# Squares on ScalarE and earlier token loads in a token norm, later weight products in a feed-forward norm

**Trace summary.** How to read it: one execution, slowest core, us unless ns; L and a number is a source line. 1 busy time by engine, 2 the same in 40 slices (tenths; PEclk the granted TensorE clock), 3 DMA queues, 4 the chain that set the end, 5 groups by cost and what they waited for, 6 DMA issues and landing times. The chain is left out here.

```text
span 4369.6 us, 105195 instructions
## 1 busy us (share of the span) xinstructions
PE 3607.3 (83%) x42910; PEld 1883.5 (43%) x42910; DVE 2433.1 (56%) x3169; ACT 1850.9 (42%) x3379; POOL 657.9 (15%) x845
## 2 busy tenths in 40 slices
PE   0489999999999999999996558999899987555554
PEld 0144444444444444444442236777655553233332
DVE  6356666566665665666652676555788875221221
ACT  0334445444454444454442324554455544233332
POOL 0101111111111111111100213122344430000000
PEclk9689999999999999999998769999999999555555
DMA  6422323233233332333310510000000000000000
GB/s 121 100 75 75 76 71 93 68 77 81 70 88 84 76 80 71 73 89 74 73 51 10 121 34 3 3 3 3 11 19 14 19 15 0 1 19 0 19 19 19
DMA packets 95256, 218.43 MB, mean 50 GB/s; under 512 B 38843, under 2 KB 47171, under 8 KB 94883
## 3 DMA queue, kind: packets, MB, share of 16 engines
q1 hardware_dynamic: 65379, 124.35, 12.2%
q0 software_dynamic: 29504, 88.48, 8.2%
HBM read 49.06 MB, written 25.37 MB: 17 GB/s over the span
## 5 line engine op out<-in xcount | busy, mean ns | idle before, releaser
L450 PE MATMUL ps<-conv_hi,cw_glu_hi 128*128 128x512 f16 x2048 | 779.7, 381 | 4.7 <-DVE conv_lo L681 4.7
L451 PE MATMUL ps<-conv_lo,cw_glu_hi 128*128 128x512 f16 x2048 | 777.5, 380 | 0.0
L452 PE MATMUL ps<-conv_hi,cw_glu_lo 128*128 128x512 f16 x2048 | 777.4, 380 | 0.0
L1870 PE MATMUL ps<-rn_yx,fw_vw 128*32 128x32 f32 x4096 | 331.4, 252 | 298.5 <-ACT rn_yx L1882 296.3
L691 DVE SCALAR_TENSOR_TENSOR conv_th<-ps,cw_bglu,conv_th 128x512 f32<-128x512 f32 x256 | 192.2, 751 | 432.1 <-PE ps L452 430.9
L379 POOL DMA_DIRECT2D conv_zb<-conv_zt x384 | 194.2, 512 | 1494.9 <-PE ps L435 876.4
L1870 PEld LDWEIGHTS ps<-rn_yx,fw_vw 128*32 128x32 f32 x4096 | 193.5, 141 | 436.5 <-ACT rn_yx L1882 434.1
L1882 ACT ACTIVATE rn_yx<-ps 64x32 f32<-64x32 f32 x1024 | 195.6, 191 | 432.7 <-PE ps L1870 432.7
L450 PEld LDWEIGHTS ps<-conv_hi,cw_glu_hi 128*128 128x128 f16 x2048 | 200.2, 98 | 344.3 <-DVE conv_sv L695 62.9
L435 PE MATMUL ps<-conv_zb,cw_toep 64*32 64x64 f32 x8192 | 286.4, 219 | 73.3 <-DMA conv_za<-conv_zt 64.3
L435 PEld LDWEIGHTS ps<-conv_zb,cw_toep 64*32 64x32 f32 x8192 | 245.8, 107 | 183.7 <-issue 183.7
(11 more groups left out here) (345 smaller groups left out, 6378.2 us busy)
## 6 DMA issues: line engine op xcount, KB each, us to landing
conv_za<-conv_zt SPq DMA_DIRECT2D x128, 264.0 KB, 4.4
conv_zb<-conv_zt POOLq DMA_DIRECT2D x128, 264.0 KB, 4.8
conv_za<-conv_zt SPq DMA_DIRECT2D x256, 131.9 KB, 5.4
conv_zb<-conv_zt POOLq DMA_DIRECT2D x256, 131.9 KB, 5.5
prep_xall<-in_x_dram SPq DMA_DIRECT2D x8, 1024.0 KB, 30.1
conv_xin<-in_x_dram SPq DMA_DIRECT2D x32, 256.0 KB, 3.5
conv_xo<-in_x_dram POOLq DMA_DIRECT2D x64, 128.0 KB, 2.7
conv_tokens<-conv_xo POOLq DMA_DIRECT2D x64, 128.0 KB, 2.4
```

What stands on the lines that cost most here:

```text
L450: pe.matmul(o, w.glu_hi[:, k, col], t.hi[:, par, k, tok], start=(k == 0), stop=False)
L451: pe.matmul(o, w.glu_hi[:, k, col], t.lo[:, par, k, tok], start=False, stop=False)
L452: mm = pe.matmul(o, w.glu_lo[:, k, col], t.hi[:, par, k, tok], start=False, stop=(k == CH - 1))
L1870: mm = pe.matmul(ps[k:k + Q, n % 8, 0:B], f.vw[:, k:k + Q], t.yx[:, n, :], start=True, stop=True)
```

**Old kernel.**

| what | value |
|---|---|
| median of 3 runs (lowest to highest) | 4364.31 us (4363.96 to 4368.05) |
| profiled execution: its time, its span | 4371.12 us, 4369.6 us |
| PE busy | 3607.3 us (83%) |
| DVE busy | 2433.1 us (56%) |
| ACT busy | 1850.9 us (42%) |
| POOL busy | 657.9 us (15%) |
| granted TensorE clock, mean | 0.89 |

**Task.**

```python
x = x + conv_layer(group_norm(x))
t = to_tokens(x)                          # 32 x 1024 tokens of 64 channels
t = t + attention(ln_t(t))                # starts with a layer norm of its own
t = t + ffn(ln_t(t))                      # W, batch norm, recurrence with V

def ln_t(v, eps=1e-05):
    m = jnp.mean(v, axis=-1, keepdims=True)
    s = jnp.var(v, axis=-1, keepdims=True)
    return (v - m) / jnp.sqrt(s + eps)

def ffn(x, W, V, gamma, beta):
    Wx = jnp.einsum('bti,hi->bth', x, W)  # then batch norm with gamma, beta
    # step: yt = sigmoid(wx_t + yt @ V.T), over 1024 positions
```

**Modification.** Three edits. The loads of the tokens move from token_norm into attn_prepare, where SyncE issues them after the weight loads and before the store of the tap row; their semaphores are made outside of both stages. The squares of token_norm move from GpSimd to ScalarE, whose program becomes pipeline(act, HB, [square, deviations]). In ffn_norm the products that turn W and V, and VectorE's copies of them, move from the start of the programs to just ahead of the first projection and the first statistics.

```diff
--- before.py
+++ after.py
@@ -782,7 +782,17 @@
         ql=([P, B, LM], F32), kl=([P, B, LM], F32), zt=([P, NM, LM], F32), av=([P, B, 2, C], F32)))
 
 
-def attn_prepare(nc, i, a, ps, tap_d):
+def load_tokens(sp, a, src_d, t_in):
+
+    for k, landed in enumerate(t_in):
+        n = HB // len(t_in)
+        for h in range(2):
+            b0 = HB * h + n * k
+            sp.dma_start(a.x[C * h:C * h + C, n * k:n * k + n, :],
+                         src_d[b0:b0 + n].rearrange("b c l -> c b l")).then_inc(landed, 16)
+
+
+def attn_prepare(nc, i, a, ps, tap_d, src_d, t_in):
 
     with ExitStack() as ctx:
         t = alloc(nc, ctx, "ap", dict(
@@ -800,6 +810,7 @@
                 sp.dma_start(t.wt[:, :], i.L1_attn_res_w.rearrange("h a t b -> t (h a b)")).then_inc(s.taps_in, 16)
 
 
+                load_tokens(sp, a, src_d, t_in)
                 sp.wait_ge(s.row, 1)
                 sp.dma_start(tap_d, t.rr[:, :]).then_inc(s.taps_row, 16)
                 sp.wait_ge(s.taps_row, 16)
@@ -894,13 +905,12 @@
                         dve.tensor_copy(a.taps[r, e, :, Q * q:Q * q + Q], rows[r, e, :, :])
 
 
-def token_norm(nc, a, ps, src_d, dst_d):
+def token_norm(nc, a, ps, dst_d, t_in):
 
     with ExitStack() as ctx:
         t = alloc(nc, ctx, "tn", dict(xc=([P, 2, L], F32), sq=([P, 2, L], F32), r1=([P, 2, L], F32), r2=([P, 2, L], F32),
                                       res=([P, 2, L], F32), eps2=([P, 1], F32)))
-        s = sems(nc, ctx, "tn", "t_in0 t_in1 t_in2 t_in3 mean xc sq var ln l2 r1 r2 res xt out0 out1 xh eps2")
-        t_in = [s.t_in0, s.t_in1, s.t_in2, s.t_in3]
+        s = sems(nc, ctx, "tn", "mean xc sq var ln l2 r1 r2 res xt out0 out1 xh eps2")
         out = [s.out0, s.out1]
         NL = len(t_in)
         NQ = HB // NL
@@ -910,12 +920,6 @@
         with nc.Block() as block:
             @block.sync
             def _(sp):
-                for k in range(NL):
-                    for h in range(2):
-                        b0 = HB * h + NQ * k
-                        sp.dma_start(a.x[C * h:C * h + C, NQ * k:NQ * k + NQ, :],
-                                     src_d[b0:b0 + NQ].rearrange("b c l -> c b l")).then_inc(t_in[k], 16)
-
                 def store(n, e):
                     sp.wait_ge(s.res, n + LEAD + 1)
                     for h in range(2):
@@ -946,6 +950,13 @@
                 act.preload_act_table_set("natural_log_exp_and_others")
                 act.wait_ge(s.eps2, 1)
                 act.sem_inc(s.l2, LEAD)
+                act.sem_inc(s.sq, LEAD)
+
+                def square(n, e):
+                    act.wait_ge(s.xc, n + LEAD + 1)
+                    if not isinstance(n, int) or n >= 2:
+                        act.wait_ge(s.var, n - 1)
+                    act.activation(t.sq[:, e, :], t.xc[:, e, :], ACT.Square).then_inc(s.sq, 1)
 
                 def deviations(n, e):
 
@@ -958,19 +969,11 @@
                     act.activation(t.r2[:, e, :], row(var[e]), ACT.Ln, scale=1.0 + EPS, bias=t.eps2[:, :]).then_inc(s.l2, 1)
                     act.wait_ge(s.l2, n + LEAD + 1)
                     act.activation(t.r2[:, e, :], t.r2[:, e, :], ACT.Exp, scale=-0.5).then_inc(s.r2, 1)
-                pipeline(act, HB, [deviations])
+                pipeline(act, HB, [square, deviations])
 
             @block.gpsimd
             def _(pool):
                 pool.memset(t.eps2[:, :], EPS * EPS).then_inc(s.eps2, 1)
-                pool.sem_inc(s.sq, LEAD)
-
-                def square(n, e):
-                    pool.wait_ge(s.xc, n + LEAD + 1)
-                    if not isinstance(n, int) or n >= 2:
-                        pool.wait_ge(s.var, n - 1)
-                    pool.tensor_tensor(t.sq[:, e, :], t.xc[:, e, :], t.xc[:, e, :], ALU.mult).then_inc(s.sq, 1)
-                pipeline(pool, HB, [square])
 
             @block.vector
             def _(dve):
@@ -1727,10 +1730,11 @@
             @block.tensor
             def _(pe):
 
-                pe.wait_ge(s.w_in, 16 * 7)
-                pe.matmul(wx[:, 0, 0:C], f.wdup[:, :, :].rearrange("p h n -> p (h n)"), a.ident[0:C, 0:C], start=True, stop=True)
-                pe.matmul(wx[0:C, 1, 0:C], f.v[:, :], a.ident[0:C, 0:C], start=True, stop=True).then_inc(s.prod, 1)
-                pe.wait_ge(s.wts, 1)
+                def weights():
+                    pe.wait_ge(s.w_in, 16 * 7)
+                    pe.matmul(wx[:, 0, 0:C], f.wdup[:, :, :].rearrange("p h n -> p (h n)"), a.ident[0:C, 0:C], start=True, stop=True)
+                    pe.matmul(wx[0:C, 1, 0:C], f.v[:, :], a.ident[0:C, 0:C], start=True, stop=True).then_inc(s.prod, 1)
+                    pe.wait_ge(s.wts, 1)
 
                 def means(n, e):
                     pe.wait_ge(s.xc, n + 1)
@@ -1746,6 +1750,8 @@
                     mm.then_inc(s.var, 1)
 
                 def project(n, e):
+                    if isinstance(n, int) and n == 0:
+                        weights()
                     pe.wait_ge(s.xn, n + LEAD + 1)
                     pe.wait_ge(s.st, n)
                     for k in range(2):
@@ -1775,15 +1781,6 @@
             def _(dve):
                 dve.sem_inc(s.xc, LEAD)
                 dve.sem_inc(s.xn, LEAD)
-                dve.wait_ge(s.prod, 1)
-                dve.wait_ge(s.pool, 1)
-                for h in range(2):
-                    r = slice(C * h, C * h + C)
-                    dve.tensor_copy(f.wt[r, r], wx[r, 0, 0:C])
-                    for g in range(2):
-                        dve.tensor_scalar(f.halfavg[r, C * g:C * g + C], a.ident[r, r], 0.5, None, ALU.mult)
-                dve.tensor_copy(f.vw[0:C, :], wx[0:C, 1, 0:C]).then_inc(s.wts, 1)
-
                 def center(n, e):
                     dve.wait_ge(s.mean, n + 1)
                     dve.wait_ge(s.xn, n + 1)
@@ -1793,7 +1790,19 @@
                     dve.wait_ge(s.rs, n + 1)
                     dve.tensor_tensor(item(f.xn, n), t.xc[:, e, :], t.rs[:, e, :], ALU.mult).then_inc(s.xn, 1)
 
+                def weights():
+                    dve.wait_ge(s.prod, 1)
+                    dve.wait_ge(s.pool, 1)
+                    for h in range(2):
+                        r = slice(C * h, C * h + C)
+                        dve.tensor_copy(f.wt[r, r], wx[r, 0, 0:C])
+                        for g in range(2):
+                            dve.tensor_scalar(f.halfavg[r, C * g:C * g + C], a.ident[r, r], 0.5, None, ALU.mult)
+                    dve.tensor_copy(f.vw[0:C, :], wx[0:C, 1, 0:C]).then_inc(s.wts, 1)
+
                 def statistics(n, e):
+                    if isinstance(n, int) and n == 0:
+                        weights()
                     dve.wait_ge(s.wx, n + 1)
                     for k in range(2):
                         o = f.stats[:, 2 * n + k, :] if isinstance(n, int) else f.stats[:, bass.ds(n * 2 + k, 1), :].squeeze(1)
@@ -1951,8 +1960,9 @@
             prepare(nc, i, w, bank, kp_d)
             conv(nc, i, w, bank, t_d)
         a = attn_weights(nc, ctx)
-        attn_prepare(nc, i, a, ps, tap_d)
-        token_norm(nc, a, ps, t_d, res_d)
+        t_in = list(sems(nc, ctx, "tok", "in0 in1 in2 in3"))
+        attn_prepare(nc, i, a, ps, tap_d, t_d, t_in)
+        token_norm(nc, a, ps, res_d, t_in)
         landmarks(nc, a, ps)
         attention(nc, a, ps, res_d)
         f = ffn_weights(nc, ctx)
```

**Effect.** The kernel now needs 0.99% more time.

The changed kernel took 4408.52 us (median of 4 runs, 4407.14 to 4410.97), the kernel before 4365.54 us in the same comparison: ratio 1.0099, 95% interval 1.0087 to 1.0111, so 43.0 us slower. The profiled execution took 4409.75 us (span 4408.2 us).

The account below looks back on a forecast made before the run. VectorE was taken to pace the token norm, a chain of small transfers the preparation ahead of it. Loads +26, squares +17 and feed-forward norm -4 gave +39 us: 4403 us, range 4380 to 4412.

Parts of the forecast that it names:

- The loads: Preparation: tap-row store behind eight token loads lands near 2439 instead of 2401.4, norm starts near 2453; 26 us lost.
- The 14.6 us from there to the norm: Preparation: time from the tap-row store's issue to the token norm's start, all of it dependent on that store.
- The 2.5 us allowed for a store of the token norm: Residual store behind the token loads: some 2.5 us allowed for itself, leaving about 40.5 us for the loads.
- The squares: Token norm: VectorE waits for ScalarE's square, Ln and Exp; 9.4 instead of 8.17 us per item, about +17 us.
- The feed-forward norm: Feed-forward norm: means begin 8.2 us earlier, first projection's wait for VectorE's copies gives back some 4; net -4 us.
- The way to a faster kernel: Small transfers pass token loads, loop runs at VectorE's 6.3 us per item; norm loses 30 us, near 4330; faster 0.06.

**Why the prediction was right.**

Forecast was 4403 us, 39 us more than before, with a range of 4380 to 4412; the time was 4408.5 us, 43.0 us more. The main cause of the slower time is two waits that the change makes: small dependent transfers stand behind eight token loads of 1 MB each, which made the way to the token norm's first means 26.6 us longer, and VectorE's normalize stands behind ScalarE's square of the next item, which made the token norm 19.2 us longer.

- **The loads, forecast +26 us: +26.6 us.** The prediction took it that the queue keeps order, so that the tap row's store, issued behind the loads, lands when they are through, and that everything between that store and the token norm hangs on it. In the changed kernel the store is issued 9.8 us later in the stage, as SyncE issues the loads first, and the reads of the tap row start 30.75 us after its issue instead of 1.2 us. The first means no longer wait 12.6 us for their tokens, and still they come 61.63 us after the preparation's start instead of 35.04. With the move of the loads alone the kernel took 4392.6 us against 4369.8. With the loads issued behind the small transfers instead of ahead, and all else as in the changed kernel, it took 4376.9 us against 4370.8, and the reads followed the store's issue after 1.2 us again.
- **That 26 us met 26.6 us so closely is partly luck.** From the first load's issue to the store's landing the forecast took 41 us and it was 42.7. The 14.6 us from there to the norm were counted from the store's issue and not from its landing; it was 13.3 us to the first means. The two errors nearly cancel. The 2.5 us allowed for a store of the token norm was taken from no row; in the changed kernel, with no load under way, such a store landed after 3.0 us.
- **Order in one queue was not the whole of it.** With the changed kernel's loads issued from ScalarE's queue the store's reads came 4.4 us after its issue, but these reads of 8 KB took 10.1 us instead of 1.7, and the first means came 39.85 us after the preparation's start. That kernel took 4390.3 us against 4369.8 before, only part of the way back. The prediction did not say this, and its number did not depend on it.
- **The squares, forecast +17 us: +19.2 us.** The mechanism was right: ScalarE's order is square of item n+1, then Ln and Exp of item n, and so VectorE centers and waits. It idles 50.5 us in 15 items (3.4 us each; before, 13.2 us in 8), where the forecast took 3.2 us from a row of the feed-forward norm, where VectorE waited 50.7 us in 16 items. The mis-sized term is the loop's pace, forecast 9.4 us per item and measured 9.65 us; before it was 8.17, with the one wait of 5.2 us for a store behind the loads in it. That wait goes with the loads: their move alone shortened the token norm from 138.2 to 134.8 us, so the squares on top of it cost 22.6 us. With the squares on ScalarE alone, the kernel before took 20.2 us more. With the changed kernel's squares put between the two roots, the same work took 7.03 us per item and the kernel 4378.5 us against 4369.8: the order costs, not the work. TensorE's granted clock in the token norm fell from 0.76 to 0.73 with the change, but the products do not set this pace, as ScalarE waited 0.4 us in all for the variances.
- **The feed-forward norm, forecast -4 us: -3.9 us.** The means begin 8.2 us earlier in the stage, and the first projection waits 6.38 us for VectorE's copies behind the second normalize; the stage went from 123.00 to 119.13 us. No run had this part alone, but the stage took 123.0 and 124.1 us in the two further runs that kept the old order, and 119.5 to 119.6 us in the three with the new.
- **The way to a faster kernel, forecast near 4330 us**, wanted the small transfers to pass the loads and the loop to run at VectorE's own pace. Neither happened in the changed kernel. The loop with the reordered squares came to 7.03 us per item, where the forecast had taken 6.3 us as VectorE's own pace; no run has this order and the loads behind the small transfers together.

The forecast difference of 39 us fell 4 us short of the measured 43.0: some 2 us of it is the token norm, and the rest is less than what the unchanged landmarks and attention differ among the further runs (984.7 to 991.8 us), so its cause stays open.

**What to carry to other kernels.**

Before a big load is issued earlier, look at what is issued behind it: here a chain of small dependent transfers behind eight loads made the stage 26.6 us longer. Put such a chain first; that brought the first means forward by 35.1 us, a second queue for the loads by only 21.8 us. When work moves to another engine, its place in that engine's program matters as much as its length: read what the program does between the arrival of an input and the result that the slowest engine waits for. A neighbouring stage with the same order of work is the best source for such a wait, as it shows the idle time in a row of its own.

**What the runs showed that was not expected.**

- Transfers in different queues slowed each other unevenly: beside eight loads of 1 MB in ScalarE's queue, reads of 8 KB in SyncE's took 8.0 to 11.2 us instead of 1.6 to 1.8 in the changed kernel and 32 KB took 14.6 us instead of 1.7, while the loads themselves stayed at a median of 23.3 us (23.6 with all in one queue, 22.5 before).
- Issue time alone held a stage open: with the changed kernel's loads issued last in the preparation, VectorE was done at 2414.7 us, but the token norm began at 2418.85 us, as SyncE took 11.82 us to issue the eight loads. It cost nothing there: the first means began 12.7 us after the first load's issue, about the 12.6 us that they took from it in the kernel before, so they waited for the first tokens in any case.
- GpSimd's squares and VectorE's passes seem to have slowed each other: before, seven squares took 2.73 us instead of 1.89, and each of the seven overlaps a residual add of VectorE that took 2.30 to 2.80 us instead of 1.23; with the squares on ScalarE the longest add was 1.23 us. VectorE's busy time in the token norm fell by 12.3 us, but the new wait for the root is larger.
